# Post-norm attention block: 30 pairs of row maxima in one VectorE instruction each, startup and issue tables rearranged

## The edit

Thirty times, VectorE takes two maxima with one instruction. The PSUM banks are now one tensor of eight, and the two score tiles of a pair lie in neighbouring banks (the first pass gets banks 0 to 3); the instruction reads both, releases both with one semaphore increment on the first one's counter, and writes four-dimensionally into `mx`. In VectorE's table `2j` marks a pair. TensorE still fills the banks one by one.

At the start, ScalarE takes the turned tokens out of PSUM before it squares the weights; VectorE begins the statistics with the first load of two tiles; the second half of x is loaded ahead of w_q; the late projection of k moves ahead of the bias matmuls; GpSimd takes the second half's deviations before the bound's parts. Of the eight tiles of values, five are made before the first scores and three among them, in the place of unread matmuls. All five tables are made anew.

```diff
-S1_BANKS, S2_BANKS, ACC, DENSE = (0, 1, 2, 7), (3, 4, 5), 6, 7
+S1_BANKS, S2_BANKS, ACC, DENSE = (0, 1, 2, 3), (4, 5, 7), 6, 3
 N1, N2 = len(S1_BANKS), len(S2_BANKS)
 
 
@@ -70,63 +70,65 @@
 
 WARM, WARM_LOADED, WARM_TURNED = 20, 28, 2
 
-EARLY_BANKS = (S1_BANKS[2], ACC, DENSE, S2_BANKS[2], ACC, DENSE, S2_BANKS[2], ACC)
-SCORED = 6
+EARLY_BANKS = (S1_BANKS[2], ACC, DENSE, S2_BANKS[2], ACC, S2_BANKS[2], ACC, S2_BANKS[2])
+SCORED = 3
+AHEAD = 5
+VALUES_AFTER = {3: 5, 5: 6, 7: 7}
...
     "DVE": """
-60 onorm:0 highest:4 5 onorm:1 9 highest:5 7 onorm:2 4 highest:6 6 onorm:3 6 highest:7 12 onorm:4 5 highest:8 6
...
+2 2j 2j 2j 2j 2 2j 6 2j 2 2j 4 2j 2 2j 2j 2 2j 7 onorm:0 3 2j 7 highest:4 3 2j 2 2j 2j onorm:1 1 highest:5 1 2j
+4 onorm:2 4 2j 1 highest:6 1 2j onorm:3 4 2j 2 highest:7 8 2j 2j 2j 1 highest:8 2 onorm:4 4 onorm:5 1 2j y:0 2j
+moments1:0 2 2j highest:9 y:1 onorm:6 2j moments1:1 10 2j 3 highest:10 onorm:7 1 xk:0 2 2j xr:0 3 xk:1 xr:1 1 2j
...
+def releases():
+
+    out, counts = {}, [0] * N1
+    follows = {second: first for first, second in JOINED.items()}
+    for step, (slot, use) in S1_SLOT.items():
+        if step not in follows:
+            counts[slot] += 1
+        out[step] = slot, counts[slot]
+    for second, first in follows.items():
+        out[second] = out[first]
+    return out
+
+
+JOINED = {s: t for s, t in zip(STEPS["DVE"], STEPS["DVE"][1:]) if (s, t) in TOGETHER}
+RELEASE = releases()
...
-        banks = [ctx.enter_context(nc.psum_tensor(f"bank{i}", [P, CH], F32)) for i in range(8)]
+        every_bank = ctx.enter_context(nc.psum_tensor("banks", [P, 8, CH], F32))
+        banks = [every_bank[:, i, :] for i in range(8)]
...
                 load_weight("k")
+                load_x(2, CT, NT)
                 load_weight("q")
-                load_x(2, CT, NT)
...
-                dve.wait_ge(s_x[0], 16)
-                dve.wait_ge(s_x[1], 16)
-                moments(NORM0, 0, x_sb[:, 0:CT], CT, s_mv0)
+                for t in range(CT):
+                    if t % 2 == 0:
+                        dve.wait_ge(s_x[t // 2], 16)
+                    dve.bn_stats(stats[:, NORM0, t, :], x_sb[:, t, :]).then_inc(s_stats, 1)
+                dve.wait_ge(s_stats, CT)
+                counted[0] = CT
+                for t in range(CT):
+                    ins = dve.bn_aggr(mv[:, NORM0, t, :], stats[:, NORM0, t, :])
+                ins.then_inc(s_mv0, 1)
...
+                        if step in JOINED.values():
+                            continue
                         n, i = step[1:]
                         t0, t1, g = STAGES[n]
                         t, half, heads, w, diagonal = ITEMS[n][i]
-                        slot, use = S1_SLOT[step]
-                        bank = banks[S1_BANKS[slot]]
-                        dve.wait_ge(s1_filled[slot], use + 1)
-                        if step == FIRST_MAX[n] and n >= 2:
+                        both = [step, JOINED[step]] if step in JOINED else [step]
+                        for s in both:
+                            dve.wait_ge(*filled(s))
+                        if FIRST_MAX[n] in both and n >= 2:
                             dve.wait_ge(s_split, n - 1)
                         tiles, number = t1 - t0, len(heads)
-                        at = (heads[0] % 2 * GP + heads[0] // 2) * tiles + t - t0
-                        dve.tensor_reduce(mx[:, n % 2, half, at:at + tiles * (number - 1) + 1:tiles],
-                                          bank[:, 0:number * w].rearrange("p (h w) -> p h w", h=number), AX.X, ALU.max)\
-                           .then_inc(s1_read[slot], 1)
+                        maxima = mx[:, n % 2, half, 0:HG * tiles].rearrange("p (o h t) -> p o h t", o=2, h=GP)
+                        low = heads[0] // 2
+                        if step in JOINED:
+
+                            first = S1_BANKS[min(S1_SLOT[s][0] for s in both)]
+                            dve.tensor_reduce(maxima[:, :, low:low + number, t - t0],
+                                              every_bank[:, first:first + 2, 0:number * w]
+                                              .rearrange("p b (h w) -> p b h w", h=number), AX.X, ALU.max)\
+                               .then_inc(s1_read[RELEASE[step][0]], 1)
+                        else:
+                            dve.tensor_reduce(maxima[:, heads[0] % 2, low:low + number, t - t0],
+                                              bank_of(step)[:, 0:number * w].rearrange("p (h w) -> p h w", h=number),
+                                              AX.X, ALU.max).then_inc(s1_read[RELEASE[step][0]], 1)
...
-                for n, name in enumerate("qk"):
+                squared = [0]
+                act.wait_ge(s_vectors, 16)
+                turn_out(0)
+                for n, name in ((1, "k"), (0, "q")):
                     act.wait_ge(s_w[name], 16)
                     for k in range(KC):
-                        if n or k:
-                            act.wait_ge(s_squares, n * KC + k)
+                        if squared[0]:
+                            act.wait_ge(s_squares, squared[0])
                         act.activation(squares[:, :], w_sb[name][:, k, :], ACT.Square, accum_out=row_sum[:, n, k:k + 1])\
                            .then_inc(s_squares, 1)
-                act.wait_ge(s_vectors, 16)
-                turn_out(0)
...
-                for t in range(NT):
+                for t in range(AHEAD):
...
+                            groups[0] += 1
+                            if groups[0] in VALUES_AFTER:
+                                values(VALUES_AFTER[groups[0]])
+                            elif groups[0] > max(VALUES_AFTER):
+                                for _ in range(2 if also else 1):
+                                    keep_awake()
```

More of the change, by code:

```diff
@@ L105 @@
-V:71.0 oturn:10 oturn:11 yturn:2 aturn:3 aturn:4 oproj:3 oproj:4 kproj:2 rproj:2 yturn:3 yturn:4 kv:2 kproj:3
-rproj:3 kproj:4 kv:3 rproj:4 kv:4
+M:0.0+M:0.1 M:0.2+M:0.3 M:0.4+M:0.5 M:0.6+M:0.7 M:0.8+M:0.9 M:0.10+M:0.11 M:1.0+M:1.1 M:1.2 M:1.3 mturn:0 M:1.4
+M:1.5 M:1.6+M:1.7 M:1.8 M:1.9 M:1.10+M:1.11 M:2.0 W:0 W:1 M:2.1 W:2 M:2.2+M:2.3 W:3+W:4 mturn:1 M:2.4+W:5 M:2.5
+W:6 M:2.6 M:2.7 M:2.8+W:7 V:0.0 M:2.9+W:8 M:2.10+M:2.11 V:0.1 W:9 W:10 M:3.0+M:3.1 V:1.0 V:1.1 W:11 M:3.2+W:13
+M:3.3+W:12 M:3.4+W:15 M:3.5 W:14 M:3.6+W:17 mturn:2 V:2.0 W:16 M:3.7 M:3.8+W:19 V:3.0 M:3.9+W:18 M:3.10+W:21
@@ new lines @@
+M:3.11+W:20 V:4.0 M:4.0+W:23 oturn:0 M:4.1 W:22 W:24+W:25 M:4.2 V:4.1 V:5.0 M:4.3+W:26 M:4.4+W:27 M:4.5+W:28
+V:5.1 mturn:3 W:29 M:4.6 M:4.7+M:4.8 W:30 W:31 V:6.0 M:4.9+W:32 V:7.0 M:4.10+M:4.11 M:5.0+W:33 W:34+W:35 V:8.0
+V:8.1 M:5.1 W:36 W:37+W:38 M:5.2+M:5.3 V:9.0 V:9.1 M:5.4+W:39 M:5.5+W:40 M:5.6+W:41 V:10.0 mturn:4 V:11.0 M:5.7
+W:42 M:5.8+W:43 M:5.9 V:12.0 M:5.10+M:5.11 W:44 W:45+W:46 oturn:1 W:47 M:6.0 V:12.1 V:13.0 M:6.1+M:6.2
+M:6.3+W:48 W:49 W:50 V:13.1 V:14.0 M:6.4+W:51 M:6.5+W:52 M:6.6 W:53 mturn:5 M:6.7+W:54 oturn:2 M:6.8+W:55 V:15.0
@@ new lines @@
+M:6.9+W:56 W:57+W:58 M:6.10+M:6.11 V:16.0 V:17.0 M:7.0 M:7.1+M:7.2 W:59 W:60+W:61 V:18.0 V:19.0 V:20.0
+M:7.3+W:62 M:7.4+W:63 M:7.5+W:64 oturn:3 mturn:6 W:65 M:7.6+W:67 M:7.7 W:66 V:21.0 M:7.8+W:69 W:68 M:7.9 W:70
+M:7.10+M:7.11 V:22.0 V:23.0 M:8.0 W:71 M:8.1 W:72+W:73 V:24.0 V:25.0 M:8.2+W:75 W:74 M:8.3 M:8.4 M:8.5+W:76
+V:26.0 mturn:7 V:27.0 M:8.6+W:77 M:8.7+W:78 M:8.8+W:79 V:28.0 M:8.9 M:8.10 M:8.11 W:80 W:81+W:82 V:29.0 V:30.0
+M:8.12+M:8.13 W:83+W:84 W:85 M:8.14+M:8.15 V:31.0 V:32.0 M:9.0+W:87 V:33.0 M:9.1+W:86 M:9.2+W:89 aturn:0 oturn:4
@@ new lines @@
+aturn:1 M:9.3+W:88 W:90+W:91 M:9.4+M:9.5 mturn:8 V:34.0 M:9.6+W:93 oturn:5 M:9.7+M:9.8 W:92+W:95 M:9.9+W:94
+oproj:0 W:96+W:97 M:9.10+M:9.11 M:9.12+W:99 V:35.0 V:36.0 V:37.0 V:38.0 M:9.13+W:98 M:9.14+M:9.15 W:100+W:101
+oproj:1 oturn:6 M:10.0+W:103 M:10.1+W:102 V:39.0 M:10.2+W:105 W:104+W:107 mturn:9 V:40.0 V:41.0 M:10.3 W:106
+M:10.4+W:109 V:42.0 W:108+W:111 M:10.5+M:10.6 M:10.7+W:110 V:43.0 V:44.0 V:45.0 M:10.8 M:10.9 M:10.10+W:113
+W:112+W:115 V:46.0 V:47.0 M:10.11+W:114 M:10.12+M:10.13 W:116+W:117 V:48.0 M:10.14+M:10.15 W:118+W:119 V:49.0
@@ new lines @@
+W:120+W:121 M:11.0+W:123 yturn:0 oturn:7 yturn:1 W:122+W:125 M:11.1 W:124 V:50.0 V:51.0 V:52.0 mturn:10 V:53.0
+M:11.2 M:11.3 W:126+W:127 M:11.4+M:11.5 V:54.0 kproj:0 M:11.6+M:11.7 M:11.8+W:129 W:128+W:131 rproj:0
+M:11.9+W:130 M:11.10 M:11.11 W:132+W:133 kv:0 W:134+W:135 M:11.12+W:137 M:11.13+M:11.14 W:136 M:11.15+W:138
+V:55.0 kproj:1 W:139 W:140+W:141 mturn:11 V:56.0 V:57.0 V:58.0 W:142+W:143 rproj:1 kv:1 W:144+W:145 W:146 V:59.0
+V:60.0 V:61.0 W:147+W:148 oturn:8 aturn:2 oturn:9 W:149+W:150 V:62.0 V:63.0 W:151 W:152+W:153 oproj:2 W:154
@@ L119 @@
-y1T:2 atT:3 atT:4 relu:2 square:2 y1T:3 y1T:4 gate:2 relu:3 square:3 gate:3 relu:4 square:4 gate:4
+mrow:0 4 mrow:1 12 mrow:2 3 osum:0 10 mrow:3 4 osum:1 9 mrow:4 osum:2 11 mrow:5 3 osum:3 9 mrow:6 3 osum:4 9
```

(66 more changed lines are left out.)

65 lines of the change are left out of this document (16 added, 49 removed).

## The computation

```python
# per batch element, x is [1024, 256], 16 heads of 16
xn = (x - mean(x)) * rsqrt(var(x) + 1e-5) * gamma + beta
q, k, v = rope(xn @ Wq + bq), rope(xn @ Wk + bk), xn @ Wv + bv
scores = q @ k.T / 4                      # per head, causal mask
a = x + (softmax(scores) @ v) @ Wo + bo
y = layernorm(x + a)
xr = mu_r * y + (1 - mu_r) * y_prev       # y_prev: the token before
xk = mu_k * y + (1 - mu_k) * y_prev
out = layernorm(y + y + sigmoid(xr @ Wr.T) * (relu(xk @ Wk.T) ** 2 @ Wv.T))
```

## The kernel as it stood

| | before |
|---|---|
| median of 3 runs | 184.43 us (183.11 to 186.42) |
| the profiled execution | 183.22 us |
| its span, slowest core | 181.5 us (180.6 to 181.5) |
| granted TensorE clock, mean of core | 0.991 to 0.998 |
| PE busy | 168.9 us, 93% |
| DVE busy | 147.2 us, 81%, of which maxima 89.6 us (160 instructions) |
| ACT busy | 119.4 us, 66% |
| POOL busy | 67.0 us, 37% |
| chain that ended last | PE 36%, DVE 10% of the span |

### Profiler output for the unedited kernel

How to read it: one execution, slowest core, us unless ns; L and a number is a source line. 1 busy time by engine, 2 the same in 40 slices (tenths; PEclk the granted TensorE clock), 3 DMA queues, 4 the chain that set the end, 5 groups by cost and what they waited for, 6 DMA issues and landing times.

```text
span 181.5 us, 4858 instructions; the slowest of 8 cores (180.6 to 181.5 us)
## 1 busy us (share of the span) xinstructions
PE 168.9 (93%) x1734; PEld 104.7 (58%) x1734; DVE 147.2 (81%) x321; ACT 119.4 (66%) x256; POOL 67.0 (37%) x147
## 2 busy tenths in 40 slices
PE   6979999988999999999999999999899999989970
PEld 6954547855555554545555564655566675548850
DVE  0647999779999999999999999999988302557892
ACT  3074772610195998987898877999885988942420
POOL 3426500541034369587255123324405407203031
PEclk9999999999999999999999999999999999999996
DMA  5798336799285000000000000000000010100012
GB/s 142 207 309 209 109 126 151 192 273 215 75 165 126 6 5 3 5 0 5 6 2 5 0 5 0 0 5 5 1 0 5 1 58 5 58 4 0 2 42 74
DMA packets 12030, 11.79 MB, mean 65 GB/s; under 512 B 1285, under 2 KB 11494, under 8 KB 12006
## 3 DMA queue, kind: packets, MB, share of 16 engines
q1 hardware_dynamic: 12006, 11.48, 23.9%
HBM read 7.09 MB, written 4.19 MB: 62 GB/s over the span
## 4 chain that ended last, share of the span: by engine, by line
PE 36%; DVE 10%; POOL 2%; issue 2%; ACT 1%; POOLq 0%; DVEq 0%; ACTq 0%
PE bank L1060 11%; PE bank L1273 9%; DVE mx L792 7%; PE bank L1205 4%; PE bank L1316 4%; PE bank L1182 4%; PE bank L1282 1%; PE bank L1294 1%; POOL z L646 1%; PE bank L1253 1%; PE bank L1190 1%; DVE stats L675 1%; DVE z L865 1%; ACT zo L894 0%; DVE mhigh L803 0%
## 5 line engine op out<-in xcount | busy, mean ns | idle before, releaser
L792 DVE TENSOR_REDUCE mx<-bank 128x1 f32<-128x512 f32 (+3 forms) x160 | 89.6, 626 | 3.2 <-PE bank L1190 2.3
L968 ACT ACTIVATE probs<-bank 128x512 f32<-128x512 f32 (+2 forms) x108 | 52.2, 546 | 12.2 <-PE bank L1205 10.6
L1182 PE MATMUL bank<-k_stack,q_stack 48*128 48x512 f16 (+3 forms) x192 | 42.5, 327 | 1.4 <-DVE mx L792 1.2
L1205 PE MATMUL bank<-q_stack,k_stack 50*128 50x256 f16 (+3 forms) x288 | 37.5, 272 | 0.3 <-ACT probs L968 0.2
L968 ACT ACTIVATE probs_late<-bank 128x512 f32<-128x512 f32 (+2 forms) x52 | 26.9, 576 | 3.7 <-PE bank L1205 3.6
L1273 PE MATMUL bank<-probs,v_padded 128*32 128x256 f32 (+2 forms) x432 | 27.6, 360 | 0.0
L1182 PEld LDWEIGHTS bank<-k_stack,q_stack 48*128 48x128 f16 x192 | 13.1, 93 | 17.8 <-issue 11.7
L608 POOL TENSOR_SCALAR_AFFINE_SELECT probs<-probs 128x512 f32<-128x512 f32 x21 | 13.3, 636 | 26.1 <-ACT probs L968 26.1
L1205 PEld LDWEIGHTS bank<-q_stack,k_stack 50*128 50x128 f16 x288 | 15.6, 94 | 9.9 <-issue 6.8
L1190 PE MATMUL bank<-mask 64*128 64x128 f16 (+2 forms) x192 | 20.9, 216 | 0.0
L1273 PEld LDWEIGHTS bank<-probs,v_padded 128*32 128x32 f32 x432 | 10.7, 108 | 9.2 <-issue 5.7
(11 more groups left out here) (127 smaller groups left out, 262.1 us busy)
## 6 DMA issues: line engine op xcount, KB each, us to landing
k_stack<-k_parts SPq DMA_DIRECT2D x16, 96.0 KB, 3.6
q_stack<-q_parts SPq DMA_DIRECT2D x16, 96.0 KB, 3.7
k_parts<-parts_k SPq DMA_DIRECT2D x4, 256.0 KB, 3.2
q_parts<-parts_q SPq DMA_DIRECT2D x4, 256.0 KB, 4.1
out<-zo SPq DMA_DIRECT2D x3, 256.0 KB, 2.6
x_sb<-in_x SPq DMA_DIRECT2D x2, 256.0 KB, 2.8
x_sb<-in_x SPq DMA_DIRECT2D x1, 512.0 KB, 7.7
cos_sb<-in_cos SPq DMA_DIRECT2D x2, 256.0 KB, 6.5
```

What stands on the lines that cost most here:

```text
L792: dve.tensor_reduce(mx[:, n % 2, half, at:at + tiles * (number - 1) + 1:tiles], bank[:, 0:number * w].rearrange("p (h w) -> p h w", h=numb ...
L968: act.activation(probs_of(U)[:, heads[0]:heads[-1] + 1:2, 0:w], banks[S2_BANKS[slot]][:, 0:w * len(heads)] .rearrange("p (h t) -> p h t", ...
L1182: ins = pe.matmul(banks[S1_BANKS[slot]][:, k * w:(k + 1) * w], q_st[base:base + STACK, pair, t * P:(t + 1) * P], k_st[base:base + STACK, p ...
L1205: ins = pe.matmul(banks[S2_BANKS[slot]][:, k * w:(k + 1) * w], k_st[base:base + STACK + SHIFT, pair, j * P:(j + 1) * P], q_st[base:base + ...
```

## Timing with the edit

Slower: a run takes 8.4% more time than it did.

The changed kernel takes 200.4 us (median of 4 runs, 199.54 to 200.88), the kernel before 184.74 us (4 runs, 183.11 to 186.42): slower by 8.4%, ratio 1.084 with a 95% interval of 1.077 to 1.091. The profiled execution took 199.54 us, its slowest core 197.8 us.

A forecast was written before the change was run, and what follows sets the result against it. The prediction took VectorE and TensorE, both nearly full, to bound the kernel: 184.4 us less 1.3 (pairs) and 1.2 (start) makes 181.9, lowered to 181.6 for fewer idle gaps from new tables; range 178.8 to 184.8.

The forecast's parts named there:

- a gain of 1.3 us from the pairs: Steady part: of 2.7 us less VectorE work, 1.3 us reaches the end, only through pairs of the early stages.
- the whole startup term: Start of the kernel: turned tokens first and three tiles of values behind the first scores, together 1.2 us saved.
- taking the turned tokens first: Startup on ScalarE: turned tokens leave PSUM before the squares of the weights, which held them up; 0.6 us saved.
- three tiles of values moved behind the first scores: Before the first maxima: moving three of eight tiles cuts part of VectorE's idle 1.15 us, some 0.6 us.
- strongest way to the other side: Paired score banks: TensorE finds both busy, loses 0.15 us at each of 30 pairs; 187.7 us, no separate chance given.
- 2.5 or 2.8 us: Whole kernel: forecast gain from 184.4 us, to 181.9 by the terms or to 181.6 after leaning lower.
- The pairs' saving on VectorE: VectorE's maxima: thirty instructions fewer at 0.09 us each, whatever their width, are 2.7 us less work.
- The warning in the prediction: From 90 to 130 us: TensorE has hardly over 0.35 us idle in 20, so not all 2.7 us reaches the end.

## Review

### Why the prediction was wrong

The prediction said 181.6 us (178.8 to 184.8), a gain of 1.3 us from the pairs and 1.2 us from the start. The kernel took 200.4 us.

**The main cause is a clock that falls in the startup.** Some cores, in pairs of neighbours, have their granted TensorE clock cut from 1.00 to 0.81 at 16 us, during the projections, and stay at 0.81 until about 175 us. In a kernel in which TensorE is busy 19.8 of every 20 us this costs 16.3 us: the cores with a fall take 197.6 us on average (20 core spans), those without 181.25 (12). It happened in 4 of 4 executions of the changed kernel and in 5 of 32 of the kernel before. With the old startup put back, pairs and new tables kept, the kernel took 185.92 us, ratio 1.003 (0.998 to 1.007). With only the new startup put into the kernel before it took 202.3 us, ratio 1.095, and with only its first part (ScalarE takes the turned tokens first, TensorE makes both halves of k's projection ahead of the bounds matmul, VectorE and GpSimd in the order that goes with it) 202.66 us, a fall in 6 of 6 executions.

The Trainium skill, "TensorE: Matmul & The Clock Gate", section "Seeing it yourself", describes a peak-current limiter that takes TensorE to 13/16 of its clock when several cores of a die run dense matmuls. The level agrees with this trace (13/16 = 0.81). Which cores it takes does not: the Trainium skill says the whole die, here it was pairs, as on die 0, where cores 0 and 1 kept 0.988 and 0.987 and cores 2 and 3 had 0.840 and 0.841. That a current limit lies behind it is the Trainium skill's statement; no run here measured a current.

**The step that failed** is the whole startup term: taking the turned tokens first "gives 0.6 us", with three tiles of values moved behind the first scores 1.2 us. It priced the new order by who waits for whom, with every matmul at the old speed. The order itself changed the speed, and 16.3 us were lost where 1.2 should have been won. The windows of the kernel before said clock 1.00, and the prediction never asked whether that would hold when all eight cores start their projections in another order. Its strongest way to the other side was that TensorE would stall at the paired banks (187.7 us); that did not happen: on core 5, which kept its clock, TensorE's score matmuls waited 1.0 us in all for maxima, against 1.2 us before.

**Without the fall most of the forecast gain would have been missing too.** The spans of cores without a fall went from 181.4 us (246 core spans of the kernel before) to 181.25, not by 2.5 or 2.8 us.

- The pairs' saving on VectorE was put at 2.7 us, 0.09 us for each instruction, from the difference between widths. With each maximum taken alone VectorE was busy 90.70 us on the tile of maxima, with the pairs 88.83: 1.9 us, 0.06 each. At the end nothing of it could be made out, where 1.3 was forecast: cores without a fall took 181.25 us with the pairs and 181.5 with each maximum alone, less apart than they scatter. TensorE was as full as before (busy 19.80 us of 20, against 19.82). The warning in the prediction (TensorE has hardly 0.35 us idle in 20) fits that; the 1.3 us it still allowed did not show.
- The turned tokens did come earlier, by 1.06 us on core 5, of which 0.6 from ScalarE's order as forecast. But TensorE gave 0.98 us of it back at once, waiting for GpSimd's bound parts, a wait that the kernel before does not have and the prediction left out: q's projection started at 16.24 us (16.13 before) and the tiles of values at 29.18 (28.99 before).
- The first maximum came 0.73 us earlier there, where 1.2 was forecast, and this came from moving three tiles of values behind the first scores. That step left out what TensorE would do in their place: it stood idle for 1.62 us before the first scores, by our reading until their operands had been loaded (the profile names no releaser), and on cores 0, 1 and 4 its clock then dropped to 0.50 while the first scores ran. The first exponential's scores start at 48.57 us on core 5 (49.67 before) but at 50.29 on core 0 (49.44 before).
- Where the clock stays whole, part of the gain is there. With the old startup but the pairs, the new tables and the moved values, cores with a mean clock of 0.99 or more took 179.9 us (34 core spans) against 181.2 (220) of the kernel before, 1.3 us less. But 42 of that kernel's 76 core spans without a fall lay under 0.99, against 26 of 246 before, and the slowest core decides: the time stayed the same. (These cores were sorted by their clock; no run takes the drop away by itself.)

What stays open: which property of the new order brings the clock down. It does not need the pairs (each maximum alone: fall in 6 of 6), nor ScalarE's order or that of the loads (both put back: 4 of 4), nor the stop of TensorE ahead of the bounds matmul (taken away: 9 of 9). The kernels that fall share k's two half projections in a row and VectorE's order that goes with it: 37 of 38 executions against 11 of 57. They also share GpSimd's new start (the second half's deviations ahead of the bound parts), which was tried without the other two only in a kernel whose clock stood at 0.50 for some microseconds between 12 and 20 us on every core of its profile (no fall in 4). None of the three was tried alone.

### What to carry to other kernels

On eight cores with TensorE full, read the granted clock of every core before any other row, and over several executions. The kernel here fell in 5 of 32 executions before anything was changed, and a change of order in its startup, meant to save waits, made the fall the rule: take a fall in some executions as a warning. Price such a change with two numbers, the waits that it saves and the time at the lower clock (here 16 us against 1), and bring the startup and the steady part in as separate changes, so that one does not hide the other. Fewer, longer instructions saved VectorE 1.9 us here and the kernel nothing that could be made out, with TensorE busy 19.8 us of every 20. And before work is moved out of one engine's wait, ask what the engine will do there instead: here it stood idle, and its clock dropped.

### What the runs showed of the hardware

- TensorE's granted clock has a level of 0.81 beside 1.00 and 0.50. It came within half a microsecond and stayed for some 160 us (core 2 of the changed kernel: 0.81 up to 174 us, 1.00 from 176; TensorE was busy all of the time until 174 us and 1.37 us of the 2 behind 176). Core 5 of the same execution did the same work at 1.00 (from 90 to 130 us).
- It comes by pairs of neighbouring cores. In all 95 executions of this study, the kernel before among them, both cores of a pair fell or neither did, and one pair of a die could run at full clock beside a fallen one. The two cores of a pair fall together: with k's projections put first in the kernel before, cores 6 and 7 fell at about 16.5 us and cores 2 and 3 at about 21.5.
- With the clock fallen the new tables, with the moved values, do help: cores with a fall take 199.9 us with the old tables and the new startup, 197.0 with the new tables and single maxima, 197.6 with the pairs. Cores at a mean clock of 0.99 or more show it less: 181.2 us in the kernel before, 180.3 with the new tables and single maxima (3 core spans), 180.6 with the pairs (5).
- A joined reduction over two banks of 512 elements takes 1.21 us against 1.25 for two single ones: joining gives back 0.04 us there, not the 0.09 us that comparing the widths of single ones (512 and 384 elements) suggests.
- TensorE's clock dropped to 0.50 between 35.5 and 38 us on cores 0, 1 and 4 of the changed kernel, behind stops of 2.40, 1.75 and 1.27 us, and stayed whole on core 5 behind one of 1.62 us.
